# The group statistics of images two to four taken inside the first loop instead of ahead of it

**Profiler page.** How to read it: one execution, slowest core, us unless ns; L and a number is a source line. 1 busy time by engine, 2 the same in 40 slices (tenths; PEclk the granted TensorE clock), 3 DMA queues, 4 the chain that set the end, 5 groups by cost and what they waited for, 6 DMA issues and landing times. The chain is left out here.

```text
span 1903.8 us, 29582 instructions
## 1 busy us (share of the span) xinstructions
PE 1408.7 (74%) x8800; PEld 1211.5 (64%) x8800; DVE 1178.7 (62%) x3961; ACT 940.8 (49%) x2027; POOL 844.3 (44%) x864
## 2 busy tenths in 40 slices
PE   2398878787878888787878743999999999913322
PEld 2377667676767667676767633888888888812222
DVE  7457676676767676676767564555655656535555
ACT  0375545455545555464545333666666666501111
POOL 1334545445454545454554352565565565610000
PEclk9998979889888988898888766999999999955555
DMA  9333232322223221212121115444444444359997
GB/s 343 114 115 95 80 97 67 99 69 87 89 81 95 81 73 67 76 59 84 56 73 45 56 61 195 156 156 154 153 158 148 157 151 161 107 204 328 313 320 275
DMA packets 118074, 252.30 MB, mean 133 GB/s; under 512 B 40608, under 2 KB 54176, under 8 KB 113568
## 3 DMA queue, kind: packets, MB, share of 16 engines
q1 hardware_dynamic: 82976, 159.94, 26.5%
q0 software_dynamic: 26112, 71.60, 10.6%
q10 hardware_dynamic: 8832, 18.89, 2.6%
HBM read 136.80 MB, written 117.80 MB: 134 GB/s over the span
## 5 line engine op out<-in xcount | busy, mean ns | idle before, releaser
L1583 POOL DMA_INDIRECT answers<-yy,dest_i x288 | 292.3, 1015 | 232.9 <-DVE dest_i L1697 156.9
L1452 POOL DMA_INDIRECT sent<-tn,slot_s x256 | 254.3, 993 | 172.4 <-DVE mix L1305 100.2
L1444 POOL TENSOR_TENSOR rs<-ve,halves 128x4 f32<-128x4 f32 x64 | 66.4, 1042 | 329.3 <-DVE ve L1131 329.3
L755 PE MATMUL o_bank<-vv,at 128*128 128x256 f32 x512 | 171.6, 467 | 30.5 <-DVE tt L1197 19.2
L1709 DVE TENSOR_TENSOR xl<-m_bank,xh 128x512 fp32r<-128x512 f32 x144 | 95.6, 688 | 152.1 <-issue 110.0
L1805 PE MATMUL m_bank<-ident,tot 128*128 128x128 f32 x256 | 63.0, 427 | 165.3 <-DVE tot L1790 165.3
L1632 PE MATMUL s_bank<-band,hh 128*128 x576 | 167.6, 291 | 6.0 <-DVE yy L1724 5.2
L1805 PEld LDWEIGHTS m_bank<-ident,tot 128*128 128x128 f32 x256 | 50.2, 223 | 177.9 <-DVE tot L1790 177.9
L1632 PE MATMUL s_bank<-w_s,hh 128*128 x576 | 160.8, 279 | 0.0
L1632 PE MATMUL s_bank<-band,hl 128*128 x576 | 160.6, 279 | 0.0
L1673 ACT ACTIVATE hid<-m_bank,b1s 128x512 f32<-128x512 f32 x144 | 95.1, 687 | 126.3 <-issue 80.6
(11 more groups left out here) (214 smaller groups left out, 4054.5 us busy)
## 6 DMA issues: line engine op xcount, KB each, us to landing
xin<-sent SPq DMA_DIRECT2D x72, 516.0 KB
got<-answers SPq DMA_DIRECT2D x32, 1024.0 KB, 7.7
xs<-in_x SPq DMA_DIRECT2D x32, 512.0 KB, 9.2
raw<-in_x SPq DMA_DIRECT2D x32, 512.0 KB, 3.5
residual<-tt SPq DMA_DIRECT2D x32, 512.0 KB, 4.8
res<-residual SPq DMA_DIRECT2D x32, 512.0 KB, 9.1
out_x<-fin ACTq DMA_DIRECT2D x32, 512.0 KB, 7.7
answers<-yy,dest_i POOLq DMA_INDIRECT x288
```

Source lines behind the costliest of these rows:

```text
L755: last = eng.matmul(o_bank[:, 0:C], at[:, k % 2, j, :], vv[:, value_slot(it.block("B"), k + j), 0:C], start=(j == 0), stop=(j == 1))
L1444: eng.tensor_tensor(rs[:, n, :], ve[:, n, :], halves[:, 0, 0:KT], ALU.pow).then_inc(root.sem, 1)
L1452: eng.indirect_dma_start(sent, bass.IndirectOffsetOnAxis(slot_s[:, par, j, k:k + 1], 0), tn[:, par, k, :], None).then_inc(scattered[par], 16)
L1583: eng.indirect_dma_start(answers, bass.IndirectOffsetOnAxis(dest_i[:, slot, k:k + 1], 0), yy[:, slot, k, :], None).then_inc(rows_out[slot] ...
```

**Timings so far.**

- median of 3 runs: 1902.46 us (1901.06 to 1904.34)
- profiled execution: 1905.74 us, span 1903.8 us
- PE, DVE, ACT, POOL busy: 74%, 62%, 49%, 44% of the span
- first loop, 120 to 1140 us: PE 813.97, DVE 698.55, ACT 535.84, POOL 507.91 us busy
- granted TensorE clock there: 0.86
- DMA share, 20 to 40 us and 120 to 1140 us: 1.05 and 0.24

**Task.**

```python
def _gn(v, G=32, eps=1e-5):
    B_, C_, H_, W_ = v.shape
    g = v.reshape(B_, G, C_ // G, H_, W_)
    m = jnp.mean(g, axis=(2, 3, 4), keepdims=True)
    s = jnp.var(g, axis=(2, 3, 4), keepdims=True)
    return ((g - m) / jnp.sqrt(s + eps)).reshape(v.shape)
...
def _forward(x, Wq, bq, Wk, bk, Wv, bv, Wo, bo):      # 3 x 3 local attention
    mean = jnp.mean(x, axis=(2, 3), keepdims=True)
    var = jnp.var(x, axis=(2, 3), keepdims=True)
    xn = (x - mean) * jax.lax.rsqrt(var + EPS)
    p = jnp.pad(xn, ((0, 0), (0, 0), (PAD, PAD), (PAD, PAD)))
...
    attn = jax.nn.softmax(logits, axis=-1)
    ctx = jnp.einsum('bhwn,bhwnc->bhwc', attn, Vw)
    out = ctx @ Wo + bo
...
x = x + _L0_conv_ref(_gn(x), ...)
t = _to_tokens(x)
t = t + _L1_attn_ref(_ln_t(t), L1_attn_Wp, L1_attn_bp, L1_attn_Wg)
t = t + _L1_ffn_ref(_ln_t(t), L1_ffn_router_w, L1_ffn_w1, L1_ffn_b1, L1_ffn_w2, L1_ffn_b2)
x = _from_tokens(t, x)
```

**Modification.** Ahead of the loop, VectorE now takes the first image's 8 blocks and 4 blocks of the second (`EARLY`). The other 20 blocks are loaded into two buffers (`xs1`) and taken inside the loop, one per iteration, behind `best_of`; the scales of an image are worked out in steps spread over the iterations ahead of its first block. The scales are used by image, without the table `tab`; the border rows of an image are set to zero by a memset. The constants for the loop are made ahead of the statistics. At the loop's end the order also changes: the first two experts' `lower_parts` move from behind `scaled` to ahead of `best_of`, two others move behind the tables, TensorE's last iterations have an order of their own, and the last block's `summed` and its store stand behind all iterations.

```diff
 # ahead of the loop, SyncE
-                if NI > 1:
-                    with eng.Fori(1, NI) as img:
-                        for i in range(XR):
-                            eng.wait_ge(x_done[i], img)
-                            eng.dma_start(xs[:, i, :, :],
-                                          xv[:, :, bass.ds(img, 1), i * BT:(i + 1) * BT])\
-                               .then_inc(x_seen[i], 16)
-                for blk in range(XROWS):
+                load_rows(eng, 0)
+                for i in range(EARLY):
+                    eng.wait_ge(x_done[i], 1)
+                    eng.dma_start(xs[:, i, :, :], xv[:, :, 1, i * BT:(i + 1) * BT]).then_inc(x_seen[i], 16)
+                for blk in range(1, XROWS):
                     load_rows(eng, blk)
...
 # ahead of the loop, VectorE (the statistics of all images, their scales and the table are taken out)
+                for i in range(XR + EARLY):
+                    eng.wait_ge(x_seen[i % XR], i // XR * 16 + 16)
+                    for c in range(CC):
+                        last = eng.bn_stats(stats[:, c, i, :], xs[:, i % XR, c, :])
+                    last.then_inc(x_done[i % XR], 1)
+                    if i == XR - 1:
+                        eng.wait_ge(x_done[i], 1)
+                        block_means(eng, 0)
+                group_spread(eng, 0, s_bank[1])
+                group_variance(eng, 0, s_bank[1])
+                channel_variance(eng, 0)
+                image_scales(eng, 0)
                 eng.wait_ge(folded, 3)
+                eng.wait_ge(scaled_images, 1)
+                eng.sem_inc(prepared, 1)
...
+        AHEAD = 14
+        EARLY = AHEAD - IB - 2
+        def seen_at(img, blk):
+            return img * IB - AHEAD + blk
+        SEEN = [(img, blk) for img in range(1, NI) for blk in range(IB) if seen_at(img, blk) >= -2]
...
 # in the loop, SyncE
+                    for n, (img, blk) in enumerate(SEEN):
+                        if it.off == max(seen_at(img, blk) - 1, -2):
+                            if n >= 2:
+                                eng.wait_ge(xs1_done[n % 2], n // 2)
+                            eng.dma_start(xs1[:, n % 2, :, :], xv[:, :, img, blk * BT:(blk + 1) * BT])\
+                               .then_inc(xs1_in[n % 2], 16)
...
 # in the loop, VectorE
+                def x_seen_blocks(it):
+                    for n, (img, blk) in enumerate(SEEN):
+                        if it.off == seen_at(img, blk):
+                            eng.wait_ge(xs1_in[n % 2], n // 2 * 16 + 16)
+                            for c in range(CC):
+                                last = eng.bn_stats(stats[:, c, img * IB + blk, :], xs1[:, n % 2, c, :])
+                            last.then_inc(xs1_done[n % 2], 1)
...
                     if d:
                         scaled(it)
-                    if it.off == NB + 1:
-                        for x in range(0, 2):
-                            lower_parts(eng, x)
...
+                    if it.off == NB + 1:
+                        for x in range(0, 2):
+                            lower_parts(eng, x)
                     if d:
                         best_of(it)
-                    if it.off == NB + 1:
-                        for x in range(2, 4):
-                            lower_parts(eng, x)
+                    x_seen_blocks(it)
                     if b:
                         sum_turned(it, 2)
...
                     if b:
                         tokens(it, 3)
+                    if image_of(it, 4):
+                        channel_variance(eng, image_of(it, 4))
+                    if image_of(it, 3):
+                        image_scales(eng, image_of(it, 3))
+                    if image_of(it, 7):
+                        block_means(eng, image_of(it, 7))
...
-                for e in range(4, E):
+                for e in range(2, E):
                     lower_parts(eng, e)
...
 # in the loop, TensorE
+                    if it.off > NB:
+                        if d:
+                            tokens_turned(it, 0)
+                            tokens_turned(it, 2)
+                        if e:
+                            positions(it)
+                        if d:
+                            router(it)
+                        return
...
 # in the loop, GpSimd
+                    for i in range(2):
+                        at_ = it.off + 4 - i
+                        if at_ % IB == 0 and 0 < at_ // IB < NI:
+                            group_root(eng, at_ // IB, i)
                     if d:
-                        summed(it)
+                        if it.block("D") < NB - 1:
+                            summed(it)
                     if n:
                         halo_rows(it)
                 iterations(eng, body)
+                summed(Iteration(None, NB - 1 + LAG["D"], NB))
```

More of the change, by code:

```diff
@@ L150, in hybrid @@
         group = sb("group", [P, P])
-        ones = sb("ones", [P, P])
         onesb = sb("onesb", [P, P], bf16)
@@ L170, in hybrid @@
         wg_s = sb("wg_s", [P, 1])
-        tab = sb("tab", [P, 6, CC, NB])
+        stats = sb("stats", [P, CC, NB, 6])
+        s_all = sb("s_all", [P, CC, NI])
+        b_all = sb("b_all", [P, CC, NI])
+        mv = sb("mv", [P, CC, 2])
+        g1 = sb("g1", [P, CC])
+        g2 = sb("g2", [P, CC])
+        g3 = sb("g3", [P, CC])
         w1_s = sb("w1_s", [P, E, CC, C], f32r)
@@ L202, in pb @@
             return prep.enter_context(nc.sbuf_tensor(name, shape, dt))
+        ones = pb("ones", [P, P])
         far = pb("far", [P, 4, PW])
@@ L219, in hybrid @@
         xs = pb("xs", [P, XR, CC, BT])
[L220 to L226, removed]
         w_in = sem("w_in")
@@ L237, in hybrid @@
         kept = sem("kept")
-        d0 = sem("d0")
+        scale_step = sem("scale_step")
         g_sum = sem("g_sum")
         roots = sem("roots")
+        scaled_images = sem("scaled_images")
         prepared = sem("prepared")
@@ L251, in load_rows, with block_means @@
                 eng.dma_start(raw[:, slot, :, at:at + n], src).then_inc(x_in[slot], 16)
+        AHEAD = 14
+        EARLY = AHEAD - IB - 2
+        def seen_at(img, blk):
+            return img * IB - AHEAD + blk
+        def block_means(eng, img):
+            for c in range(CC):
+                last = eng.bn_aggr(mv[:, c, :], stats[:, c, img * IB:(img + 1) * IB, :].rearrange("p a b -> p (a b)"))
+            last.then_inc(scale_step, 1)
+            eng.wait_ge(scale_step, img * 10 + 1)
+            eng.tensor_copy(g1[:, :], mv[:, :, 0]).then_inc(scale_step, 1)
@@ new lines, in group_product, with group_spread @@
+        def group_product(eng, img, n, bank):
+            eng.wait_ge(scale_step, img * 10 + (2, 5)[n])
+            return eng.matmul(bank[:, 64 + 32 * n:64 + 32 * n + CC], group[:, :], (g1, g3)[n][:, :],
+                              start=True, stop=True)
+        def group_spread(eng, img, bank):
+            if img == 0:
+                eng.wait_ge(g_sum, 1)
+            eng.tensor_tensor(g2[:, :], g1[:, :], bank[:, 64:64 + CC], ALU.subtract).then_inc(scale_step, 1)
+            eng.wait_ge(scale_step, img * 10 + 3)
+            eng.tensor_tensor(g2[:, :], g2[:, :], g2[:, :], ALU.mult).then_inc(scale_step, 1)
+            eng.wait_ge(scale_step, img * 10 + 4)
+            eng.tensor_tensor(g3[:, :], g2[:, :], mv[:, :, 1], ALU.add).then_inc(scale_step, 1)
@@ new lines, in group_variance, with group_root, channel_variance @@
+        def group_variance(eng, img, bank):
+            if img == 0:
+                eng.wait_ge(g_sum, 2)
+            eng.tensor_scalar(g2[:, :], bank[:, 96:96 + CC], EPS, None, ALU.add).then_inc(scale_step, 1)
+        def group_root(eng, img, n):
+            eng.wait_ge(scale_step, img * 10 + (6, 9)[n])
+            g = (g2, g3)[n]
+            eng.tensor_tensor(g[:, :], g[:, :], halves[:, 0, 0:CC], ALU.pow).then_inc(roots, 1)
+        def channel_variance(eng, img):
+            eng.wait_ge(roots, img * 2 + 1)
+            eng.tensor_tensor(g3[:, :], g2[:, :], g2[:, :], ALU.mult).then_inc(scale_step, 1)
+            eng.wait_ge(scale_step, img * 10 + 7)
+            eng.tensor_tensor(g3[:, :], g3[:, :], mv[:, :, 1], ALU.mult).then_inc(scale_step, 1)
+            eng.wait_ge(scale_step, img * 10 + 8)
+            eng.tensor_scalar(g3[:, :], g3[:, :], EPS, None, ALU.add).then_inc(scale_step, 1)
@@ L253, in hybrid, with image_scales @@
+        def image_scales(eng, img):
+            eng.wait_ge(roots, img * 2 + 2)
+            eng.tensor_tensor(s_all[:, :, img], g3[:, :], g2[:, :], ALU.mult).then_inc(scale_step, 1)
+            eng.wait_ge(scale_step, img * 10 + 10)
+            eng.scalar_tensor_tensor(b_all[:, :, img], g1[:, :], -1.0, s_all[:, :, img], ALU.mult, ALU.mult)\
+               .then_inc(scaled_images, 1)
         with nc.Block() as block:
@@ L368, in _ @@
                 last.then_inc(folded, 1)
[L369 to L372, removed]
+                for n in range(2):
```

(72 more changed lines are left out.)

**Estimate beforehand.** The prediction took VectorE's statistics and scales to bound the path to the first loop's start. It summed 1902.5 - 31.5 (earlier start) + 9 (work in the loop) - 3 (loop's end) = 1877 us, 8 times in 10 between 1867 and 1889.

**After the run.** Faster: a run takes 1.7% less time than it did.

The changed kernel took 1869.89 us (median of 9 executions, 1868.05 to 1879.24), the kernel before 1903.89 us beside it (10 executions): the ratio is 0.9825, with a 95% interval of 0.9805 to 0.9846, or 29 to 37 us less. The profiled execution of the changed kernel, 1861.49 us, is the fastest of it that was seen, and its trace overstates the gain.

A forecast was written before the change was run, and what follows sets the result against it.

The forecast's parts named there:

- 64 pieces of two instructions: Ahead of the loop: VectorE takes the statistics of all four images, then the scales; normalization starts only at 67.51 us.
- The forecast of 31.5 us: Ahead of the loop: the loop starts near 36 us, at 21.7 + 0.9 + 5.4 + 8, which is 31.5 us earlier.
- 8 us for the chain: Between the end of aggregation and the loop: of 11.3 us before, an estimated 8 us stay with the shorter chain of scales.
- What returns in the loop: In the loop: 20 blocks, 27 us of VectorE, charged 0.3 us each plus 1 us for each of three images' scales: 9 us.
- the wait for the gates of the window: In the loop: VectorE idles 59.7 us in 26 occurrences, 2.3 us each, so most of a block fits into idle time.
- The loop's end: At the loop's end: sends and tail copies come about 4 us earlier, the last residual store takes back 1 us; net 3 us.
- the tail copies: Behind the sends at 1132.33 us: taken to set the second loop's first load at 1167.33 us.
- The strongest way to a slower kernel: In the loop: inserted reads delay the gates whole and take twice as long beside GpSimd, 54 us, giving 1922 us; slower 0.03.

**Why the prediction was right, and where it was off.**

The kernel became faster as forecast, and 1869.9 us lies within the range of 1867 to 1889. The likeliest time, 1877 us, was about 7 us too high, mostly by the charge for the work that was put into the loop. Ratios below are to the time of the kernel before; the changed kernel's is 0.9825.

- **Main cause.** Ahead of the loop VectorE was the limit, and 20 of the 32 blocks that it took there, with the wide chain of scales behind them, did not have to stand in the way. (The prediction spoke of 64 pieces of two instructions; it is 32 blocks, 64 instructions, and the sum went by instructions.) With the change the first normalization starts at 35.17 instead of 67.51 us. Some 27 us of this are the 40 instructions that left, and 5 us the chain of scales behind them, which takes 6.2 instead of 11.3 us up to the normalization. The early start and the statistics in the loop alone, with the loop's end in its old order, give 29.5 us of the gain (ratio 0.9845, 24 to 35 us by its interval). That VectorE's work there sets the start is shown by dose: four blocks put back ahead of the loop moved the first normalization from 35.17 to 40.21 us.
- **The size of this term.** The forecast of 31.5 us was 0.8 us short, and in part by luck. It allowed 8 us for the chain, 1.8 us too much, and was about 1 us short ahead of that, mostly as VectorE idles 0.82 us for the second image's first block, which the sum left out.
- **What returns in the loop** was the step that was mis-sized. I charged 9 us, 0.3 us for each of 20 blocks and 1 us for each of three images' scales; neither size was taken from a row. The 17 iterations that hold 16 of the blocks, and most of the scales, grew by 2.5 us in the traces. With the blocks left out, the kernel was 7 us faster by the ratios, but its same iterations were not shorter (544.91 against 542.36 us); with each block's statistics taken twice it was 4.4 us slower. So the cost is small: the points give 0 to 7 us for 27 us of work, the intervals do not exclude up to about 15, and the runs do not place it more closely.
- **Why it is small.** The prediction named the wait for the gates of the window, 2.3 us an occurrence, and there most of the block does go: the wait is 1.2 us on average with the blocks in. It overlooked that a second wait of about 4 us, for the first window denominator, stands right behind it (50.3 us in 12 occurrences before). With the statistics moved behind the gates, so that only this second wait could take them, the time stayed (0.9821 against 0.9825). With the same statistics moved to where TensorE soon needs VectorE's scaled rows and choices, the kernel took 28 us more, a ratio of 0.9972. So it is the place in VectorE's order that makes 27 us of work cheap, not its busy share, which is 73% and 72% in the two cases.
- **The loop's end.** I forecast 3 us. With the old order put back 3.8 us were lost by the ratios, within the noise of the times; in the traces the stretch from the last gates to the experts' first load is 54.57 us before, 50.10 after, and 55.97 with the order put back. The sends did start earlier (16.65 instead of 19.57 us after the last gates), which is the named mechanism. It had one more part than the prediction saw: GpSimd's sum, beside the experts' weight parts, took 4.37 us instead of 2.18, and the slow cast ended only with it. That the tail copies then set the experts' first load was only assumed; that load comes 8 us after the last residual store is issued, and whether the copies, the sends or the store hold it wasn't tried.
- **The strongest way to a slower kernel** was that GpSimd's sends beside it make the block twice as long and that it delays the gates whole. The block's instructions took 670 to 694 ns in the loop, 29 of the 40 of them beside a send, and 675 to 695 ns ahead of it, so nothing was stretched. The other half, a block wholly on the path, is what the ill-placed statistics showed, 1.41 us a block.

**What to carry to other kernels.**

When the first part of a loop needs only a part of a long preparation, the rest can be spread over the loop, if it is put ahead of a wait that its engine has anyway. Look for that wait in the timeline of one iteration, follow the waits for one or two more steps behind it, and test the place: here one order of the same instructions costs a few us and another 28. Ahead of the loop, time on the engine that sets the start came off the kernel nearly whole here: the start 32 us earlier, with the loop's end in its old order, made the kernel 29.5 us faster.

**What the runs showed of the hardware.**

**A stretch of the same work varied by 15 us, together with its granted clock.** The 14 iterations at the loop's end that hold no blocks run the same work in the changed kernel and in six variants of it, and took 448.83 to 464.35 us, with a granted clock of 0.87 in the shortest and 0.83 in the longest. Over these seven traces the clock is lower the longer the stretch is; which of the two leads is not shown. Within an iteration it alternates between its two levels. Windows of the changed kernel: the stretch and its us, busy us and (instructions) of PE, PEld, DVE, ACT and POOL, the granted clock, the DMA share and GB/s:

```profile
504.00:508.00 4.00, 1.57 (x10) 1.16 (x10) 1.50 (x2) 0.41 (x2) 3.86 (x3) 1.00 0.19 66
508.00:518.00 10.00, 8.21 (x29) 6.91 (x30) 6.71 (x27) 3.15 (x7) 0.12 (x1) 0.51 0.62 173
520.00:530.00 10.00, 9.94 (x81) 9.15 (x82) 8.89 (x34) 6.87 (x16) 5.78 (x8) 1.00 0.00 1
```

**A cast of 0.16 us took 2.15 us beside GpSimd's sum** of 128 x 1024 elements, and ended within 0.03 us of it; with the sum moved behind the sends it took 0.16 us. The sum itself, 2.2 us elsewhere, took 4.37 us there, beside four VectorE subtractions of 128 x 512 elements, and ended 2.0 us after the last of these. The Trainium skill, "SBUF — State Buffer", section "SBUF: two separate sides", describes a port pair that VectorE and GpSimd share as an exclusive lock, for VectorE instructions in a two-port mode or with two SBUF inputs: the one that starts first has it for the whole instruction, and the other is blocked. The ends that coincide agree. The block's statistics, one input of 128 x 512, were not stretched beside GpSimd's sends (at most 694 ns).

**What ends the wait for the first denominator is not settled.** VectorE and ScalarE are released from it almost together (540.64 and 540.51 us in one iteration), about 2 us after TensorE's first window products end, and the profile names only a remote semaphore.
